# Delta rule: VectorE's, ScalarE's and GpSimd's loops take two heads in a round

### What does this kernel compute?

```python
def step(S, inp):                       # one token of one head
    qt, kt, vt, gt, bt = inp
    S = S * jnp.exp(gt)[..., :, None]
    u = (vt - jnp.einsum('bhk,bhkv->bhv', kt, S)) * bt[..., None]
    S = S + kt[..., None] * u[..., None, :]
    ot = jnp.einsum('bhk,bhkv->bhv', qt, S)
    return (S, ot)
...
q = l2norm(short_conv(hidden_states @ Wq, conv_q_w)) * D ** (-0.5)
k = l2norm(short_conv(hidden_states @ Wk, conv_k_w))
v = short_conv(hidden_states @ Wv, conv_v_w)
g = -jnp.exp(A_log) * jax.nn.softplus(hidden_states @ Wfa @ Wfb + dt_bias)
beta = jax.nn.sigmoid(hidden_states @ Wb)
o = rmsnorm(kda_scan(q, k, v, g, beta), o_norm_w) * jax.nn.sigmoid(hidden_states @ Wga @ Wgb)
o = o.reshape(B, T, H * D) @ Wo
```

### What was edited?

Three loops over 16 heads become loops over 8 pairs of heads, with eight steps written out in a round instead of four. The head is now twice the loop's register plus 0 or 1. The operations, their order on each engine and the values waited for are the same. TensorE's loop and the queue of loads, one head in a round, are left.

```diff
 # VectorE
-            with dve.Fori(0, H) as h:
-                for b in range(B):
+            with dve.Fori(0, H // 2) as two_heads:
+                for hb in range(2 * B):
+                    h, b = two_heads * 2 + hb // B, hb % B
                     n, n1, b1, p, q = h * B + b, h * B + b + 1, (b + 1) % B, b % 2, (b + 1) % 2
 # ScalarE
-            with act.Fori(0, H) as h:
-                for b in range(B):
+            with act.Fori(0, H // 2) as two_heads:
+                for hb in range(2 * B):
+                    h, b = two_heads * 2 + hb // B, hb % B
                     n, n1, b1, p, q = h * B + b, h * B + b + 1, (b + 1) % B, b % 2, (b + 1) % 2
 # GpSimd
-            with pool.Fori(0, H) as h:
-                for b in range(B):
+            with pool.Fori(0, H // 2) as two_heads:
+                for hb in range(2 * B):
+                    h, b = two_heads * 2 + hb // B, hb % B
                     n, n1, p, q = h * B + b, h * B + b + 1, b % 2, (b + 1) % 2
```

### What did one profiled run look like?

One profiled execution on the slowest core, in us unless ns is written; L12 is line 12 of the kernel. 1 busy time (PEld: TensorE's weight loads), 2 busy tenths in 40 slices (PEclk: granted clock), 3 DMA queues, 4 the chain that ended last, 5 costly groups with the idle time before them and its releaser, 6 DMA issues. The chain is left out here.

```text
span 2524.4 us, 96698 instructions
## 1 busy us (share of the span) xinstructions
PE 2249.6 (89%) x38442; PEld 1699.4 (67%) x38442; DVE 1725.4 (68%) x4482; ACT 1353.0 (54%) x3011; POOL 1179.7 (47%) x1478
## 2 busy tenths in 40 slices
PE   3869896799999999999999999999999999995796
PEld 2445574577777777777777777777777777774464
DVE  5773364677777777777776777777777777776412
ACT  2243114566666666666665666666666666664312
POOL 0002002566665665656655666556656666652100
PEclk9989997899999999999999999999999999997898
DMA  1067810000000000000000000000000000000001
GB/s 62 1 188 215 230 46 17 15 12 5 11 5 11 5 11 5 13 11 5 11 5 11 5 11 5 13 11 5 11 5 11 5 11 5 13 3 25 28 1 33
DMA packets 23797, 68.91 MB, mean 27 GB/s; under 512 B 6849, under 2 KB 16290, under 8 KB 19490
## 3 DMA queue, kind: packets, MB, share of 16 engines
q1 hardware_dynamic: 22690, 60.89, 7.9%
q0 software_dynamic: 768, 2.62, 0.4%
HBM read 58.78 MB, written 4.72 MB: 25 GB/s over the span
## 5 line engine op out<-in xcount | busy, mean ns | idle before, releaser
L1892 POOL TENSOR_TENSOR da_kqP<-da_kqP,da_dec 128x512 f32<-128x512 f32 x449 | 541.9, 1207 | 551.0 <-PE bank L1281 459.8
L1466 DVE SCALAR_TENSOR_TENSOR da_y<-bank,da_hc,da_y 128x511 f32<-128x511 f32 (+2 forms) x585 | 433.6, 741 | 11.1 <-ACT da_y L1695 4.1
L1236 PE MATMUL bank<-da_xs,da_w 128*128 128x512 f16 x1170 | 322.3, 386 | 0.0
L1895 POOL TENSOR_TENSOR da_kQ<-da_kQ,da_dec 128x256 f32<-128x256 f32 x449 | 305.9, 681 | 0.0
L1318 PE MATMUL bank<-da_MTs,da_Yf 64*64 64x32 f32 x6144 | 254.6, 222 | 44.4 <-ACT da_Yf L1748 22.0
L1520 DVE TENSOR_TENSOR da_AT<-bank,da_mask 128x128 f32<-128x128 f32 x385 | 110.5, 287 | 256.9 <-PE bank L1281 231.3
L1318 PEld LDWEIGHTS bank<-da_MTs,da_Yf 64*64 64x64 f32 x6144 | 220.0, 136 | 74.2 <-issue 65.1
L1771 ACT ACTIVATE da_U<-bank 128x128 f32<-128x128 f32 x260 | 72.1, 277 | 328.8 <-PE bank L1345 328.8
L1748 ACT ACTIVATE da_Yf<-bank 128x128 f32<-128x128 f32 x384 | 107.4, 280 | 250.4 <-PE bank L1303 250.2
L1303 PEld LDWEIGHTS bank<-da_M,da_AT 64*64 64x64 f32 x5120 | 176.8, 136 | 75.6 <-issue 52.5
L1303 PE MATMUL bank<-da_M,da_AT 64*64 64x32 f32 x5120 | 212.5, 224 | 0.0
(11 more groups left out here) (304 smaller groups left out, 4763.0 us busy)
## 6 DMA issues: line engine op xcount, KB each, us to landing
ex_wgu<-in_ex_wgu SPq DMA_DIRECT2D x16, 1408.0 KB
ex_wd<-in_ex_wd SPq DMA_DIRECT2D x16, 704.0 KB
da_w_raw<-in_da_w SPq DMA_DIRECT2D x17, 512.0 KB, 3.2
da_wo_raw<-in_da_wo SPq DMA_DIRECT2D x17, 128.0 KB, 2.0
x<-in_x SPq DMA_DIRECT2D x1, 2048.0 KB, 8.2
ex_tab<-ex_xh SPq DMA_DIRECT2D x1, 2048.0 KB, 11.0
ff_w_raw<-in_ff_w SPq DMA_DIRECT2D x1, 2048.0 KB, 9.5
out_x<-x SPq DMA_DIRECT2D x1, 2048.0 KB, 7.5
```

The lines of the kernel that those rows point to most:

```text
L1236: mm = mmul(out, w[:, pw, r, :], src[:, px, c, b * L:(b + 1) * L], start=i == 0 and (s >= 3 or c == 0), stop=i == 2 and (s >= 3 or c == KC ...
L1466: v.scalar_tensor_tensor(out=y[:, s, k:L], in0=pj[s][:, 0:L - k], scalar=hc[:, s * TAPS + 3 - k:s * TAPS + 4 - k], in1=y[:, s, k:L], op0=A ...
L1892: g.tensor_tensor(r, r, f[:, :, 0].unsqueeze(1).unsqueeze(3).to_broadcast([P, 2, nb, w_]), ALU.mult).then_inc(scaled, 1)
L1895: g.tensor_tensor(k, k, f[:, :, 1].unsqueeze(2).to_broadcast([P, nb, w_]), ALU.mult).then_inc(scaled, 1)
```

### How long did it take before?

| | |
|---|---|
| time, median of 3 (lowest to highest) | 2527.87 us (2523.21 to 2531.66) |
| the profiled execution: its own time, its span | 2526.36 us, 2524.4 us |
| mean granted TensorE clock in it | 0.957 of full speed |
| TensorE matmuls busy | 2249.6 us, 89% of the span |
| VectorE, ScalarE, GpSimd busy | 1725.4, 1353.0, 1179.7 us (68%, 54%, 47%) |
| TensorE busy from 1000 to 1100 us, in the delta rule | 96.44 us of 100 |
| VectorE, ScalarE, GpSimd busy in the same stretch | 76.58, 64.56, 63.37 us |

### Faster or slower?

Slower: a run takes 0.71% more time than it did.

| | before | after |
|---|---|---|
| time, median (lowest to highest), 9 runs each | 2523.98 us (2507.37 to 2535.65) | 2540.74 us (2533.25 to 2551.84) |
| ratio after to before, 95% interval | | 1.0071 (1.0039 to 1.0104) |
| the profiled execution, its span | 2526.36, 2524.4 us | 2547.15, 2545.4 us |
| mean granted TensorE clock in it | 0.957 | 0.948 |

The change makes the kernel slower by 0.7%, 16.8 us by the medians. Busy time hardly moves: VectorE 1725.4 to 1724.5 us, ScalarE 1353.0 to 1353.3, GpSimd 1179.7 to 1181.0. What moves is how the loops go back to their start.

The account below looks back on a forecast made before the run. The prediction took TensorE to set the pace in the delta stage. Six fetching jumps at 3.4 to 6 us, 20 to 36 us, less 2 us saved, gave about 26 us more: 2554 us, range 2523 to 2582.

Parts of the forecast that it names:

- Slower, because the doubled bodies must be fetched again at each jump: VectorE's and probably ScalarE's doubled loop bodies outgrow what is kept on chip, so each jump fetches; slower by over 0.3%: chance 0.67.
- One of seven jumps is hidden under TensorE's own: VectorE and ScalarE jump in the same place; one of their seven jumps falls on TensorE's own, leaving six to pay.
- The jumps saved are worth next to nothing: Eight jumps fewer on each of three engines save at most about 0.3 us each, 2 to 3 us in all, 0.1%.
- A pause of either engine longer than a fraction of a microsecond reaches the end: In the delta stage VectorE and ScalarE return to TensorE within fractions of a microsecond, so any longer pause delays the end.
- 3.4 to 6 us a jump, 26 us net: Six jumps waiting for code, estimated from TensorE's own jump, cost 20 to 36 us; less 2 us saved, about 26.
- The slower clock behind the stop: After TensorE's own jump, 3.88 us idle, the round took some 6 us more with the slower clock behind it.

### Why was the prediction right in its direction and high in its size?

**The main cause.** The doubled loop body of ScalarE no longer stays on chip, so six of its seven jumps back to the start wait for code, 1.6 to 2.4 us each, at the one place where TensorE needs ScalarE's next copy at once. With ScalarE's loop alone at two heads the kernel took 2537.91 us, 1.0063 (1.0039 to 1.0087) of the kernel before, with 42 packets on the small instruction queue where there were none; the whole change measured 1.0071 (1.0039 to 1.0104). With VectorE's alone it was 1.0000 (0.9981 to 1.0019), and one run with GpSimd's alone took 2519.49 us against a median of 2525.91.

**Slower, because the doubled bodies must be fetched again at each jump: right.** The small instruction queue moved no packet from 600 to 2240 us before and 128 after. GpSimd's body, which the prediction didn't name, was fetched too: 35 packets with its loop alone at two heads. The Trainium skill, page "Runtime: NRT & Kernel Launch", section Instruction fetch mechanics, says that code is brought in ahead only in sequence, and that a taken branch whose target lies outside the kept window stalls for a fetch. The trace agrees with both halves: ScalarE lost 11.0 us in six jumps with the two-head loops, while VectorE and ScalarE written out over all heads, with 50 packets brought in over the same stretch, lost none.

**One of seven jumps is hidden under TensorE's own: right.** VectorE and ScalarE each show six waits for issue, and at the seventh jump TensorE's 3.42 us for its own code covers theirs.

**The jumps saved are worth next to nothing: right, and even less than the 2 us booked.** With no jump left on VectorE and ScalarE the ratio to before was 0.9997 (0.9977 to 1.0017).

**A pause of either engine longer than a fraction of a microsecond reaches the end: this step failed for VectorE.** The prediction named VectorE first, ScalarE only probably, and did not ask which of the two waits TensorE feels. The waits are of about the same length (9.8 and 11.0 us in six), but TensorE needs ScalarE's copy about half a microsecond after the jump and VectorE's transpose only after some 3 us of other matmuls. With VectorE's loop alone changed, of 1.44 us idle at one jump 0.32 reached TensorE.

**3.4 to 6 us a jump, 26 us net: mis-sized.** It was taken from TensorE's own jump, 3.88 us idle in a step some 6 us longer. ScalarE's wait was 1.6 to 2.4 us, and TensorE's extra stop was 1.9 us a jump. The slower clock behind the stop was rightly counted in: granted 0.50 from 1160 to 1165 us behind one jump, 1.00 before it. In the profiled execution the six steps that follow these jumps grew by 4.0 us each, inside the range, but the delta rule's other 57 steps were 8.1 us shorter together; the medians moved by 16.8 us, 2.8 a jump. One profiled execution can't say which of its other steps differ by chance, so the medians hold.

The measured 2540.74 us lies inside the range of 2523 to 2582 and 13 us under the 2554 given. Four of the 13 come from the starting point, 2527.87 us in the prediction and 2523.98 over nine runs; the rest is the mis-sized term.

### What carries over to other kernels?

A longer loop body saves a jump only if the jump cost something: look first at the operations on both sides of it, and at whether the instruction queue is silent while the loop goes round. Once the body has outgrown what stays on chip, put few jumps, or none, on the engine whose first result the pacing engine needs at once; an engine whose result is needed microseconds later can take the same wait for nothing. A short stop of TensorE can cost more than its length where the clock falls behind it: here 1.9 us of stop went with 4.0 us of step in the profiled execution, and with 2.8 us a jump by the medians.

### What was not expected of the hardware?

- GpSimd's doubled body is about as long as VectorE's single one, and yet the two went different ways: VectorE's 373 instructions went round without a packet, GpSimd's 378 were fetched in every round (35 packets). One limit for both engines would have to lie between these two; whether there is one, or each engine has its own, no run here tells.
- Loops that outgrow what stays fetch more than straight code does: VectorE's and ScalarE's two-head loops moved 50 + 42 packets from 600 to 2240 us, both written out over all heads 50 together. In part that is because straight code is shorter, some 443 instructions a head for the two engines against 622, as no head is computed in registers; at the straight code's packets per instruction the loops would have moved about 70, an estimate. The last bytes fetched ahead of a jump seem to go unused; this was not tried.
- ScalarE's wait for code at a jump, 1.6 to 2.4 us in the whole change, was about half of TensorE's at its one jump, 3.88 us before and 3.42 after.
